# Second stage of a routed feed-forward kernel: accumulating scatters replaced by gather, VectorE add and plain scatter

### What does this kernel compute?

```python
x = x + gnn(layernorm(x))                 # x @ W.T + bias, W built from 21250 edges
h = layernorm(x)
topk_values, idx = top_k(h @ router.T, 2)
g = softmax(topk_values)
for the two experts e of a row:
    y = gelu(h @ w1[e].T + b1[e]) @ w2[e].T + b2[e]
    x_out[row] += g * y                   # starting from x
```

### What does the change do?

`acc` is gone: the first stage writes x straight into `out`. For each tile, GpSimd gathers the tile's rows of `out` into `sofar` (`take_sofar`), VectorE adds the gated result to them (`sum_rows`), and GpSimd scatters the sum back into `out` (`put_rows`). The rows of different tiles of one expert are disjoint, so the gather of a tile waits only for the puts of earlier experts' tiles (`starts`), which makes an expert's first tile wait for the put just ahead of it. VectorE has one `sum_rows(i - 1)` in turn i, ahead of `sum_y(i)`. GpSimd's order in a turn is: gather of rows for tile i + 3, put of tile i - 1, gather of `out` rows for tile i. The block copies on SyncE are gone.

```diff
@@ -155,7 +154,8 @@
         xln = sb("xln", [P, D], F32)
         ysum = xln[:]
         xln2 = sb("xln2", [P, D], F32)
-        wsum = xln2[:]
+        gated_y = xin[:, 0, :]
+        sofar = xln2[:]
         xTs = sb("xTs", [P, 3, 2, KB, P], F16)
         xT = xTs[:, 0:2]
         x2T = xTs[:, 2]
@@ -212,11 +212,11 @@
 
         ftab = sb("ftab", [1, 2, TMAX], I32)
         last_tile = sb("last_tile", [1, E], I32)
-        before = sb("before", [1, TILES + 1], F32)
-        needed = sb("needed", [1, TILES], I32)
+        starts = sb("starts", [1, TMAX], I32)
         ents = sb("ents", [P, 8, 4], I32)
         gidx = sb("gidx", [P, 1], I32)
         dest_i = sb("dest_i", [P, 1], I32)
+        dest_o = sb("dest_o", [P, 1], I32)
 
 
         psA = ctx.enter_context(nc.psum_tensor("psA", [P, 2, HALF], F32))
@@ -365,7 +365,7 @@
                     sp.wait_ge(row_out[1 - u % 2], 16 * (TILES // 2))
                 if u >= 0:
                     sp.wait_ge(S["x1_done"], u + 1)
-                    sp.dma_start(acc[tile_start(u):tile_start(u) + P, :], x1[:, u % 2, :]).then_inc(x1_out[u % 2], 16)
+                    sp.dma_start(out[tile_start(u):tile_start(u) + P, :], x1[:, u % 2, :]).then_inc(x1_out[u % 2], 16)
                 if 1 <= t < TILES - 1:
                     load_gnn_bias(t + 1)
                 if 4 <= t < 4 + RING:
@@ -391,18 +391,6 @@
                     sp.wait_ge(S["lo_done"], UNITS * (e - 1) + u + 1)
                     load_unit(e, u, u)
                 load_bias(e)
-            sp.wait_ge(S["needed_done"], 1)
-            with sp.Fori(0, TILES - 1) as t:
-                tiles_needed = sp.value_load(needed[0:1, bass.ds(t, 1)], min_val=E - 1, max_val=TILES_MAX)
-                sp.wait_ge(S["y_added"], 16 * tiles_needed)
-                start = within(P * t, 0, N - P)
-                sp.dma_start(out[bass.ds(start, P), :], acc[bass.ds(start, P), :]).then_inc(S["out_done"], 16)
-            start = P * (TILES - 1)
-            sp.wait_ge(S["y_added"], 16 * sp.value_load(needed[0:1, TILES - 1:TILES],
-                                                        min_val=E - 1, max_val=TILES_MAX))
-            sp.dma_start(out[start:N, :], acc[start:N, :]).then_inc(S["out_done"], 16)
-            sp.wait_ge(S["out_done"], 16 * TILES)
 
 
         @block.gpsimd
@@ -502,21 +490,53 @@
             for h in range(2):
                 pool.wait_ge(x1_out[h], 16 * (TILES // 2))
 
-            def add_rows(i):
-                pool.wait_ge(S["y_added"], 16 * i)
-                pool.tensor_copy(dest_i[:], ents[:, bass.ds(i & 7, 1), 1:2].rearrange("p a n -> p (a n)")
-                                 ).then_inc(S["dest_done"], 1)
+            def entry(i, column):
+                return ents[:, bass.ds(i & 7, 1), column:column + 1].rearrange("p a n -> p (a n)")
+            def take_sofar(i):
+                if not (isinstance(i, int) and i == 0):
+                    pool.wait_ge(S["sofar_in"], 16 * i)
+                    pool.sem_inc(S["pool_passed"], 1)
+                pool.tensor_copy(dest_i[:], entry(i, 1)).then_inc(S["dest_done"], 1)
+                ahead = pool.value_load(starts[0:1, i:i + 1] if isinstance(i, int) else starts[0:1, bass.ds(i, 1)],
+                                        min_val=0, max_val=TILES_MAX)
+                pool.wait_ge(S["rows_put"], 16 * ahead + 16)
+                pool.sem_inc(S["pool_passed"], 1)
                 pool.wait_ge(S["dest_done"], i + 1)
-                pool.wait_ge(S["y_done"], i + 1)
                 pool.sem_inc(S["pool_passed"], 1)
-                pool.indirect_dma_start(acc, bass.IndirectOffsetOnAxis(ap=dest_i[:, 0:1], axis=0), yout, None,
-                                        compute_op=ALU.add).then_inc(S["y_added"], 16)
-            with pool.Fori(0, last) as i:
+                pool.indirect_dma_start(sofar, None, out, bass.IndirectOffsetOnAxis(ap=dest_i[:, 0:1], axis=0),
+                                        bounds_check=N - 1, oob_is_err=False).then_inc(S["sofar_in"], 16)
+            def put_rows(i):
+                pool.wait_ge(S["rows_put"], 16 * i + 16)
+                pool.sem_inc(S["pool_passed"], 1)
+                pool.tensor_copy(dest_o[:], entry(i, 1)).then_inc(S["dest_o_done"], 1)
+                pool.wait_ge(S["dest_o_done"], i + 1)
+                pool.sem_inc(S["pool_passed"], 1)
+                pool.wait_ge(S["sum_done"], i + 1)
+                pool.sem_inc(S["pool_passed"], 1)
+                pool.indirect_dma_start(out, bass.IndirectOffsetOnAxis(ap=dest_o[:, 0:1], axis=0), yout, None,
+                                        bounds_check=N - 1, oob_is_err=False).then_inc(S["rows_put"], 16)
+            pool.wait_ge(S["gidx_done"], 3)
+            pool.indirect_dma_start(sofar, None, rows, bass.IndirectOffsetOnAxis(ap=gidx[:, 0:1], axis=0)
+                                    ).then_inc(S["rows_put"], 16)
+            pool.wait_ge(S["rows_put"], 16)
+            gather(3)
+            take_sofar(0)
+            with pool.Fori(1, last) as i:
                 gather(i + 3)
-                add_rows(i)
-            add_rows(last)
+                put_rows(i - 1)
+                take_sofar(i)
+            put_rows(last - 1)
+            take_sofar(last)
+            put_rows(last)
+            pool.wait_ge(S["rows_put"], 16 * last + 32)
 
 
         @block.scalar
@@ -669,8 +689,8 @@
             def gated(i):
                 act.wait_ge(S["ysum_done"], i + 1)
                 if not (isinstance(i, int) and i == 0):
-                    act.wait_ge(S["y_added"], 16 * i)
-                act.activation(yout, ysum, ACT.Copy,
+                    act.wait_ge(S["sum_done"], i)
+                act.activation(gated_y, ysum, ACT.Copy,
                                scale=ents[:, bass.ds(i & 7, 1), 2:3].rearrange("p a n -> p (a n)").bitcast(F32)
                                ).then_inc(S["y_done"], 1)
 
@@ -1064,7 +1083,6 @@
             T_(dve.tensor_scalar(cnti[:], cnti[:], 7, None, ALU.arith_shift_right))
             T_(dve.tensor_scalar(cnts[:, 2, :], cnti[:], 1.0, None, ALU.max))
             T_(dve.tensor_tensor_scan(cnts[:, 4, :], cnts[:, 3, :], cnts[:, 2, :], 0.0, ALU.mult, ALU.add))
-            c_tab.inc(dve.tensor_scalar(before[:, TILES:TILES + 1], counts[:, E - 1:E], 1.0, None, ALU.max))
             c_tab.inc(dve.tensor_scalar(last_tile[:], cnts[:, 4, :], -1.0, None, ALU.add))
             ti = k32[0:1, S_IT:S_IT + TMAX]
             T_(dve.tensor_tensor(tt[:, 0], ti.unsqueeze(2).to_broadcast([1, TMAX, E]),
@@ -1074,6 +1092,7 @@
             T_(dve.tensor_reduce(tf[:, 1, :], tt[:, 1], AX.X, ALU.add))
             c_tab.inc(dve.tensor_scalar(tf[:, 2, :], tf[:, 0, :], float(E - 1), None, ALU.min))
             T_(dve.tensor_tensor(tf[:, 3, :], ti, tf[:, 1, :], ALU.subtract))
+            c_tab.inc(dve.tensor_copy(starts[:], tf[:, 1, :]))
             c_tab.inc(dve.tensor_scalar(tf[:, 5, :], tf[:, 3, :], 0.0, None, ALU.is_equal))
             T_(dve.tensor_scalar(tf[:, 4, :], tf[:, 3, :], float(P), None, ALU.mult))
             c_tab.inc(dve.scalar_tensor_tensor(tf[:, 5, :], tf[:, 2, :], float(E - 1), tf[:, 5, :], ALU.is_lt, ALU.mult))
@@ -1081,10 +1100,6 @@
             T_(dve.scalar_tensor_tensor(tf[:, 5, :], tf[:, 5, :], 8.0, tf[:, 2, :], ALU.mult, ALU.add))
             dve.scalar_tensor_tensor(ftab[:, 0, 0:TMAX - 1], tf[:, 2, 1:TMAX], 16.0, tf[:, 5, 0:TMAX - 1],
                                      ALU.mult, ALU.add).then_inc(S["table_done"], 1)
-            T_(dve.tensor_scalar(needed[:], before[:, 1:TILES + 1], float(P - 1), None, ALU.add))
-            T_(dve.tensor_scalar(needed[:], needed[:], 7, None, ALU.arith_shift_right))
-            dve.tensor_scalar(needed[:], needed[:], cnts[:, 4, E - 2:E - 1], None, ALU.add).then_inc(S["needed_done"], 1)
 
             last = dve.value_load(last_tile[0:1, E - 1:E], min_val=E - 1, max_val=TILES_MAX - 1)
 
@@ -1110,6 +1125,16 @@
                 dve.scalar_tensor_tensor(ysum, psA[:].rearrange("p a n -> p (a n)"), 1.0 / SCALE, bias2,
                                          ALU.mult, ALU.add).then_inc(S["ysum_done"], 1)
 
+            def sum_rows(i):
+                dve.wait_ge(S["y_done"], i + 1)
+                dve.sem_inc(S["dve_passed"], 1)
+                dve.wait_ge(S["sofar_in"], 16 * i + 16)
+                dve.sem_inc(S["dve_passed"], 1)
+                dve.wait_ge(S["rows_put"], 16 * i + 16)
+                dve.sem_inc(S["dve_passed"], 1)
+                dve.tensor_tensor(yout, gated_y, sofar, ALU.add).then_inc(S["sum_done"], 1)
             def split_h(i):
 
                 dve.wait_ge(S["hhi_done"], i + 1)
@@ -1133,17 +1158,26 @@
                         dve.scalar_tensor_tensor(base[:, 1, :], staging[:, u, :], SCALE, base[:, 0, :],
                                                  ALU.mult, ALU.subtract).then_inc(S["lo_done"], 1)
 
-            with dve.Fori(0, last) as i:
+            def tile_of(i):
```

(15 more changed lines are left out.)

### What does the profiler show before the change?

One profiled execution on the slowest core, in us unless ns is written; L12 is line 12 of the kernel. 1 busy time (PEld: TensorE's weight loads), 2 busy tenths in 40 slices (PEclk: granted clock), 3 DMA queues, 4 the chain that ended last, 5 costly groups with the idle time before them and its releaser, 6 DMA issues.

```text
span 573.6 us, 11064 instructions
## 1 busy us (share of the span) xinstructions
PE 463.4 (81%) x2629; PEld 246.7 (43%) x2630; DVE 349.9 (61%) x676; ACT 249.0 (43%) x390; POOL 186.9 (33%) x407
## 2 busy tenths in 40 slices
PE   1156777899999994068999999999999999999820
PEld 0144444355555542033555454454544545555400
DVE  4959994578878775515738467384673755744300
ACT  0649994243344432014526356272562725522300
POOL 5574000545656655200322233222242222422210
PEclk9998998899999997567999999999999999999975
DMA  4204423799999854065677859669497793463666
GB/s 162 37 3 110 106 68 77 202 349 296 269 249 247 260 164 147 1 221 182 202 184 217 277 148 299 166 210 308 116 316 165 214 309 91 80 131 83 172 128 206
DMA packets 41182, 102.83 MB, mean 179 GB/s; under 512 B 8988, under 2 KB 17934, under 8 KB 40974
## 3 DMA queue, kind: packets, MB, share of 16 engines
q1 hardware_dynamic: 27694, 69.84, 37.4%
q0 software_dynamic: 9280, 31.50, 24.6%
q10 hardware_dynamic: 4176, 1.11, 0.9%
HBM read 75.12 MB, written 28.42 MB: 181 GB/s over the span
## 4 chain that ended last, share of the span: by engine, by line
PE 31%; DMA 19%; issue 4%; POOL 2%; DVE 1%; ACT 1%; POOLq 1%; ACTq 0%; DVEq 0%
DMA arena<-rows,gidx 17%; PE psW L1325 13%; PE psA L1348 12%; PE psT L1168 5%; DMA acc<-xb,dest_i 1%; POOL gidx L488 1%; PE psW L1335 1%; DVE xTs L1093 0%; DMA lists<-ent,slot_i 0%; ACT xb L673 0%; ACT xTs L667 0%; POOLq L108 0%; DMA ents<-lists 0%; ACT staging L600 0%; DVE xTs L915 0%
## 5 line engine op out<-in xcount | busy, mean ns | idle before, releaser
L1325 PE MATMUL psW<-arena,xTs 128*128 (+1 forms) x576 | 132.1, 387 | 3.3 <-DVE xTs L1093 3.2
L1348 PE MATMUL psA<-arena,xTs 128*128 (+1 forms) x576 | 128.2, 379 | 1.7 <-DVE xTs L1120 1.7
L1325 PEld LDWEIGHTS psW<-arena,xTs 128*128 128x128 f16 x576 | 56.3, 99 | 69.1 <-issue 6.4
L1348 PEld LDWEIGHTS psA<-arena,xTs 128*128 128x128 f16 x576 | 56.3, 98 | 64.4 <-DVE xTs L1120 1.9
L513 POOL DMA_INDIRECT acc<-xb,dest_i x24 | 42.1, 1756 | 80.4 <-ACT xb L673 80.4
L1133 DVE SCALAR_TENSOR_TENSOR arena<-staging,arena 128x1024 f32 x56 | 65.4, 1219 | 2.1 <-issue 1.2
L673 ACT ACTIVATE xb<-xln,ents 128x1024 f32<-128x1024 f32 x24 | 27.5, 1144 | 89.6 <-DMA acc<-xb,dest_i 44.2
L682 ACT ACTIVATE arena<-staging 128x1024 f32 (+1 forms) x56 | 54.5, 1046 | 22.0 <-DMA ents<-lists 22.0
L1209 PE MATMUL psA<-arena,xTs 128*128 128x512 f16 x240 | 56.7, 386 | 2.1 <-DMA arena<-staging 2.1
L1209 PE MATMUL psW<-arena,xTs 128*128 128x512 f16 x240 | 55.4, 384 | 0.0
L1185 PE MATMUL psW<-arena,xTs 128*128 x256 | 38.6, 300 | 19.5 <-issue 16.9
(11 more groups left out here) (158 smaller groups left out, 596.1 us busy)
## 6 DMA issues: line engine op xcount, KB each, us to landing
staging<-w1u SPq DMA_DIRECT2D x32, 512.0 KB, 5.2
staging<-w2u SPq DMA_DIRECT2D x32, 512.0 KB, 6.0
xb<-bias SPq DMA_DIRECT2D x10, 512.0 KB, 8.1
xb<-x POOLq DMA_DIRECT2D x10, 512.0 KB, 8.0
acc<-arena SPq DMA_DIRECT2D x10, 512.0 KB, 6.7
rows<-staging SPq DMA_DIRECT2D x10, 512.0 KB, 3.1
out<-acc SPq DMA_DIRECT2D x9, 512.0 KB, 5.0
arena<-staging SPq DMA_DIRECT2D x64, 64.0 KB, 2.4
```

What stands on the lines that cost most here:

```text
L1325: ins = pe.matmul(psH, xsT[:, part, k, :], slot[:, wpart, k // 2, cols], start=(k == 0 and part == 0 and wpart == 0), stop=(k == KB - 1 an ...
L1348: ins = pe.matmul(psA[:, b, :], hT[:, part, f, :], slot[:, wpart, 4 + f, b * HALF:(b + 1) * HALF], start=(f == 0 and part == 0 and wpart = ...
```

### How fast was the old version?

| | |
|---|---|
| time, median of 3 runs | 576.06 us (575.93 to 576.29) |
| profiled execution: its time / its span | 575.42 / 573.6 us |
| TensorE matmul busy | 463.4 us, 81% |
| VectorE / ScalarE / GpSimd busy | 349.9 / 249.0 / 186.9 us |
| 257 to 305 us: TensorE busy, granted clock, DMA share | 45.18 us, 0.93, 0.58 |
| 305 to 475 us: the same | 165.51 us, 1.00, 0.79 |
| 475 to 540 us: the same | 64.78 us, 1.00, 0.47 |
| 540 to 574 us: the same | 6.12 us, 0.66, 0.67 |
| row turns of two tiles start in the quiet stretch at | 510.75 and 522.43 us |

### What did the forecast say?

TensorE was taken to set the pace after the last weights are loaded, with row-gather waits besides in the loaded turns. The tail's 10 us gained less 5 us lost to the chain gave net 5 us: 570 us, range 557 to 589.

### Faster or slower?

The kernel now needs 1.6% more time.

The kernel after takes 584.68 us (median of 4 runs, 582.83 to 585.98), the kernel before 575.99 us in the same comparison. The ratio is 1.016, 95% interval 1.0133 to 1.0188: 8.7 us slower. The profiled execution took 584.74 us with a span of 583.0 us, against 573.6.

The account below looks back on a forecast made before the run.

Parts of the forecast that it names:

- A new chain of four landings: Second stage, three tiles an expert: landings, adds and GpSimd's work take 37 to 38 us, losing 5 us over five loaded periods.
- Row gathers no longer behind an accumulating scatter: Second stage, GpSimd's queue: issuing the row gather first gives back at most 1.4 us an expert, 7 us in all.
- The tail gives 10 us: Kernel's end: gate, last gather, add and plain scatter finish near 563 to 564 us, not 573.6, taking 10 us off.
- The last copy goes: Kernel's end: two accumulating scatters in series, then a block copy from 568.95 to the span's end at 573.6 us, are replaced.
- The strongest way to the other side: Loaded stretch: landings of 7 to 8 us stall VectorE, then TensorE; five experts lose 4 to 5 us each; slower 0.32.

### Why was the prediction wrong?

The main cause of the measured slowdown is the wait at each expert's border. The gather of output rows for an expert's first tile may start only when the scatter of the tile before has landed. This joins adds, scatters and gathers into one chain over three tiles that is longer than TensorE's work for them: 38.0 us against 35.0, where the kernel before needed 36.4. With that wait taken away (the gather reading a tensor that nothing writes) the kernel took 567.07 us, with the same other data and the wait kept 584.22: 17.2 us.

The extra adds and transfers themselves are not the cause: they are all still in the run of 567.07 us, in which every one of these turns took TensorE's own 11.7 us.

Point by point, each step of the prediction first:

- A new chain of four landings, three adds and GpSimd's issues and hand-overs at an expert's border, 37 to 38 us an expert, 5 us lost over five experts: the mechanism was right and showed in the trace just so, but the loss was set too small. The three tiles that were followed took 38.0 us, the top of that range, and 8.8 us were lost over 16 turns. A term that the sum put at nothing is in them: after one border TensorE had stood idle for 1.41 and 1.25 us, the granted clock was 0.5 (1.2 GHz) for 3.4 us, and one layer 2 took 6.76 us instead of 5.34, 1.4 us more. The four landings of the tiles that were followed were 5.77, 8.21, 4.50 and 6.25 us, 24.7 in all, and the rest 13.3 us, where 12 us plus 6 for each landing had been taken as level with the kernel before. The slowest landing is the gather right behind the border (8.1 to 9.0 us in five crossings), at which weights are loaded and a row gather is issued 2 us later. In the quiet end the gathers of 128 rows on the chain took 4.31 and 4.54 us, of which 1.04 us is the issue. The Trainium skill, "DMA: Bandwidth & Descriptors", section "Anatomy of one DMA — SWDGE (gpsimd) path", gives 2.0 us plus the bytes over 436 GB/s, which is an estimate of 3.2 us for these 512 KB. The trace has more, those 4.31 and 4.54 us in the quiet end and 4.4 to 9.0 us beside weight loads, and the trace decides.
- Row gathers no longer behind an accumulating scatter give back at most 7 us: the size was right, and it was hidden under the chain. With the border wait gone the 16 turns took 186.9 us against 193.7 before, 6.8 us less, and the median landing of a row gather from 305 to 475 us was 6.2 us against 8.5. Leaving out the copies and the padding alone, with the accumulating scatters kept, gave 1.9 of the 6.8 us; that the rest comes from the plain scatters is argued from these landings.
- The tail gives 10 us: this is the step that failed most. The tail gave 3.0 us. The work in it came out near the forecast, 15.6 us from the end of the last layer 2 to the last landing against 14.4 measured (560.3 to 574.7), but by two errors that cancel: the last gather landed 8.5 us behind that end, where 6.1 was forecast, as it stood behind the add and the scatter of the tile before; and from the end of the last add to the landing of the last scatter it took 4.4 us, not 8, the scatter carrying 76 of 128 rows. What the sum lacked is what follows the landing. There stands GpSimd's closing drain, 7.87 us, which runs alone because GpSimd had to wait for its own last scatter. It was in the trace of before, 14.25 us long and ending at 568.8 us, under SyncE's copies, and the sum took the copies for all that there was. With the last wait moved to SyncE the end shortened by 2.7 us, not by the drain's whole length.
- The last copy goes, and that is what the copies were worth: they were worth more, through all of them that ran beside the last two scatters. With x written straight to the output, the copies and the padding entries left out and the accumulating scatters kept, the kernel took 562.51 us, 13.0 us less than before; its end was 11.7 us shorter. So this half of the change was a gain of 13 us, and the gather, add and scatter in place of the accumulating scatter a loss of 22 us on top. From the spans, 583.0 - 561.0 = 22.0: 10.8 us in the 16 turns (202.5 against 191.8), 8.7 us at the end (36.5 against 27.8), 2.3 us in the varying first part, 0.3 in the quiet turns (sum 22.1, by rounding). The 10.8 us are the border wait's 15.7 us (202.5 against 186.9; 18.1 if the run with other data and the wait kept is set in place of after) less 4.9 us by which the turns without the wait are shorter than those with accumulating scatters.
- The strongest way to the other side, landings of 7 to 8 us, VectorE standing at the add with the next drain behind it, 4 to 5 us lost by each of five experts, about 588 us, with a chance of 0.32 for slower: this is what happened in mechanism, and its closeness in time is luck. The landings of the gathers of output rows had a median of 6.1 us (only those behind a border were over 8), the loss was 8.8 us and not 20 to 25, and the 10 us of tail that the 588 us still counted on were 3.0.

Set against the forecast of 570 us, of the 14.7 us missing 7 are the tail, 3.8 the chain with its lost clock, and 3.5 a first part that varies between runs; the small rest is that the forecast's terms (10 us gained, 5 lost) add up to 571, and that the profiled executions differ by 9.3 us and the medians by 8.7. Neither of the first two alone turns the sign: 7 us less is 577.7 us, 3.8 less is 580.9, against 576.0 before.

### What carries over to other kernels?

Replacing an accumulating DMA by gather, add and scatter turns one landing per tile into a chain of landings that depend on each other through memory. Add up the whole loop, every landing, hand-over and issue between two uses of the same rows, and compare it with the pace of the bounding engine; a wait that comes once in three tiles is enough to set the pace. If the add then sits in order ahead of a drain that TensorE needs, its lateness becomes TensorE's. And split a change before judging it: here one half alone was worth 13 us, and the other half cost more than that.

### What did the runs show of the hardware?

- A GpSimd that has issued indirect DMAs ends with a drain of its queue that costs time even when all has landed: 7.87 us in each of the three kernels in which GpSimd waited for its last scatter first. Where it did not wait, the drain took 9.14 us (the wait on SyncE) and 9.35 us (accumulating scatters, no copies), and 14.25 us with block copies running on the other queue. From the end of the last issue to the end of the drain that is 7.9, 7.5 and 12.4 us.
- Block copies by another queue lengthened the accumulating scatters beside them, in issue to landing: 8.43 against 6.18 us for 128 rows, and 10.7 against 5.8 us for the last one, which carried 128 rows against 76. Where no copy ran, the two kernels' scatters differed by at most 0.5 us in the quiet turns.
- TensorE's granted clock fell to 0.5 (1.2 GHz) for 3.4 us inside a busy stretch, behind two idle times of the engine in one turn (1.41 and 1.25 us; with other data and the waits kept 1.19 and 1.23, and 1.51 and 1.43 us). 24 matmuls then took 6.76 to 7.04 us, not 5.34. Not every such pair did it (1.21 and 1.22 us, with the last wait on SyncE, did not), and in the kernels without the border wait there was no drop in these turns.
- Issuing the accumulating scatter held GpSimd for 1.6 us, the plain one for 1.0 us.
